# A graph kernel of four layers on eight cores: two 256-wide products of the last layer joined to one of 512, twelve column slots, and a new order on every engine

## The chip, the cores and the metric

The kernel runs on the 8 cores of one Trainium2 chip. Each core takes 4 of the 32 graphs and works alone; nothing passes between cores. The metric is the device time in microseconds of the slowest core, the median over runs. TensorE (PE) multiplies and transposes into PSUM, VectorE (DVE), ScalarE (ACT) and GpSimd (POOL) do the rest, and SyncE (SP) issues nearly all DMAs. PE's clock has two levels, 1.2 and 2.4 GHz; a granted clock of 1.00 is the upper one.

## The reference

x is (32, 256, 256), adj (32, 256, 256) with entries 0 and 1. Four layers, each on the layer norm of x followed by a relu, each added to x:

```python
h = relu(layernorm(x)); x = x + L0(h, adj, W_qk, W_v)   # softmax over nodes of sum((q k^T / 8) * adj), times v
h = relu(layernorm(x)); x = x + L1(h, adj, adj, Wq, bq, Wk, bk, Wv, bv, Wo, bo, 256)  # 8 heads, scores * (adj + adj), softmax, Wo
h = relu(layernorm(x)); x = x + L2(h, adj, W, b)        # adj @ (h W + b) / number of neighbours
h = relu(layernorm(x)); x = x + L3(h, adj, Wv, bv, aw, ab, Wk, bk)

# L3:
Xw = X @ Wv + bv
e = leaky_relu(Xw @ aw[:d] (over columns) + Xw @ aw[d:] (over rows) + ab, 0.2)
alpha = A * exp(e); T = alpha / (rowsum(alpha) + 1e-12)
H = X @ Wk[0] + bk[0] + (T @ X) @ Wk[1] + bk[1] + (T @ T @ X) @ Wk[2] + bk[2]
return relu(H)
```

## The kernel before, in words

A graph has 256 nodes and 256 features, so each of its matrices is two tiles of 128 rows by 256 columns, and four graphs (g = 0 to 3) go through the layers interleaved. Exact products are made of two fp32r halves, a high and a low one (hi, lo), in three passes: hi x hi, hi x lo, lo x hi. One matrix product of 256 x 256 x 256 is therefore 12 matmuls, 8 in a step named `_mm` and 4 in a step named `_ml`.

The kernel names each piece of work a step: `turn3` transposes the normed x on PE, `xt3_hi` and `xt3_lo` read it out of PSUM as halves, and so on. The table `DUE` gives every step of every graph (and head) a number. `steps_in_order` sorts all steps by it, and each engine goes through that one list and issues those that are its own, in order. So `DUE` is the order on every engine. `OWNER` says for some steps which engine takes them, a letter for each graph (S is ACT, V is DVE, G is POOL). `FIRST_BANK` places each PE result in one of 8 PSUM banks, and a PE step waits until the step that `FREED_BY` names has read the bank's last content.

Layer 3 is computed from the right: xw2 = X Wk[2], xw1 = X Wk[1], xw0 = X Wk[0], then y1 = T xw2 + xw1 and hid = T y1 + xw0. The steps in order are `xw2_mm/_ml`, `e_bias`, `edge_mm`, `e_relu`, `e_exp`, `alpha` (times adj), `alpha_hi`, `alpha_lo` (halves of alpha), `y1_mm/_ml`, `a_inv` (1 / row sum), `y1`, `y1_hi`, `y1_lo`, `hid_mm`, then `hid_m0` and `hid_m1` (two matmuls each, they need `y1_lo`), `hid`, `x_out`, `store`. `xw1` and `xw0` copy their products from PSUM to SBUF (`rows`, `v_rows`), and `xw0_bias` adds `bk_row`.

Layer 1 (attention) works head by head: `scores` (8 matmuls for four heads), `masked` (DVE: scale, mask, row maximum, line 806), `neg` (POOL), `exp` (ACT, line 543), `heads_turn` (PE, four transposes), `pt` (copy of the transposed probabilities, ACT line 553 or DVE line 817), `context` (PE, 8 matmuls for four heads, line 1059). These two and `near_mm` multiply plain fp32, and the trace counts each such matmul twice. Probabilities lie in 6 row slots, transposed ones in 8 column slots: a `pt` of head number n (8 g + h) waits for the context of head n - 8.

Helper lines that stand in the rows: 925 transposes, 939 all fp32r products, 956 `w_all` and `edge_mm`, 988 the bias transpose, 1067 `r_turn` on PE; on DVE 608 `xw0_bias`, 661 low halves of weights, 684 the bias copy, 748 `w_own`, 753 `w_max`, 903 `y1_lo`, 912 `hid`; on ACT 496 high halves of weights, 507 `norm1`, 526 `w_exp`; on POOL 392 low halves.

## Time and profile before

| | us |
|---|---|
| median of 3 runs | 137.37 (137.35 to 139.74) |
| the profiled execution | 137.7 |
| its span on the slowest core (core 2) | 135.9 |
| spans of cores 1, 2, 4 (clock 0.979, 0.979, 0.980) | 135.7, 135.9, 135.8 |
| spans of cores 0, 3, 5, 6, 7 (clock 1.000, 0.992, 0.994, 0.995, 0.996) | 134.4, 134.1, 133.8, 134.3, 134.6 |
| PE busy | 128.1 (94%), 1130 matmuls |
| DVE busy | 120.1 (88%) |
| ACT busy | 89.1 (66%) |
| POOL busy | 68.4 (50%) |

The span runs from a core's first to its last instruction; the profiled execution's own time is 1.8 us more. A busy share is an average: read it by stretch. Matmuls overlap, so the duration of one is longer than the distance to the next, and what counts on a full PE is the distance from start to start.

### The profile page before, as it was taken

The page shows a single profiled execution, that of the slowest core. Times are in us where ns is not written, and L with a number is a line of the kernel's source. Part 1 is how long each engine was busy: PE and PEld are TensorE (multiplying, and loading weights), DVE is VectorE, ACT ScalarE, POOL GpSimd, SP SyncE. Part 2 cuts the span into 40 slices and gives each one's busy share as a digit, 9 for nine tenths or more (in the row PEclk, how much of TensorE's full clock was granted, in tenths as well). Part 3 has the DMA queues.
Part 4 walks back from the last instruction along what each step waited for, and adds up shares of the span by engine and source line. Part 5 has one row for each costly group of instructions (what it writes and reads, how often), then busy time and mean ns, then how long its engine had stood idle before and what let it go on. Part 6 is the DMA issues. An engine that isn't in the chain of part 4 may idle for free.

```text
span 135.9 us, 3412 instructions; the slowest of 8 cores (133.8 to 135.9 us)
## 1 busy us (share of the span) xinstructions
PE 128.1 (94%) x1130; PEld 117.0 (86%) x1130; DVE 120.1 (88%) x415; ACT 89.1 (66%) x250; POOL 68.4 (50%) x144
## 2 busy tenths in 40 slices
PE   5999999789999999999999999999999999999970
PEld 5998998689889986698869959969999999999850
DVE  1669999997979999899999989958999999979892
ACT  3115597967299987999999999915734271297400
POOL 2346428898699713259225581292616860271040
PEclk9999999959999999999999999999999999999996
DMA  3699882247600000000000000000000001101104
...
DMA packets 7672, 7.29 MB, mean 54 GB/s; under 512 B 740, under 2 KB 7528, under 8 KB 7656
## 3 DMA queue, kind: packets, MB, share of 16 engines
...
q8 instruction: 9, 0.15, 0.4%
...
q14 instruction: 7, 0.06, 0.2%
...
## 4 chain that ended last, share of the span: by engine, by line
PE 84%; DVE 9%; ACT 3%; issue 1%; POOL 0%; DVEq 0%; POOLq 0%
PE work L939 49%; PE work L925 15%; PE work L1044 6%; PE work L1059 6%; PE work L966 4%; PE work L1067 1%; DVE xt_hl L732 1%; PE work L956 1%; DVE stats L711 1%; ACT xt_hl L512 1%; PE work L1032 1%; DVE spare L912 1%; DVE x_odd L639 1%; DVE left_hl L903 1%; DVE w_k L661 1%
## 5 line engine op out<-in xcount | busy, mean ns | idle before, releaser
L543 ACT ACTIVATE heads<-heads,s_neg 128x256 f32<-128x256 f32 x64 | 32.0, 524 | 0.4 <-POOL s_neg L423 0.4
L806 DVE CUSTOM_DVE_ANT_0 heads<-work,adj_n 128x256 f32<-128x256 f32 x64 | 23.0, 417 | 1.3 <-PE work L1044 1.3
L939 PE MATMUL work<-w_h,xt_hl 128*128 128x256 f32 (+1 forms) x144 | 19.1, 283 | 0.0
L925 PE MATMUL work<-ident,heads 128*128 128x128 f32 x128 | 18.3, 276 | 0.0
L939 PEld LDWEIGHTS work<-w_h,xt_hl 128*128 128x128 f32 x144 | 17.8, 189 | 0.1
L939 PE MATMUL work<-w_v,xt_hl 128*128 128x256 f32 (+2 forms) x108 | 17.1, 305 | 0.0
L925 PEld LDWEIGHTS work<-ident,heads 128*128 128x128 f32 x128 | 14.2, 140 | 2.6 <-issue 2.2
L939 PEld LDWEIGHTS work<-w_v,xt_hl 128*128 128x128 f32 x108 | 15.0, 189 | 0.3 <-issue 0.2
L423 POOL TENSOR_SCALAR s_neg<-s_top 128x2 f32<-128x2 f32 x32 | 6.6, 216 | 15.3 <-DVE s_top L806 15.2
L939 PE MATMUL work<-left_hl,adj_hl 128*128 128x258 f32 (+1 forms) x96 | 13.7, 287 | 0.4 <-ACT left_hl L591 0.3
L543 ACT ACTIVATION_READ_ACCUMULATOR heads<-heads,s_neg 128x1 f32 x64 | 13.9, 217 | 0.0
L939 PEld LDWEIGHTS work<-left_hl,adj_hl 128*128 128x128 f32 x96 | 12.2, 189 | 1.0 <-issue 0.5
L553 ACT ACTIVATE heads<-work 128x512 f32<-128x512 f32 x21 | 11.9, 612 | 0.8 <-PE work L925 0.8
L436 POOL TENSOR_TENSOR rstd<-var_eps,half 128x2 f32<-128x2 f32 x16 | 11.7, 732 | 1.3
L512 ACT ACTIVATE xt_hl<-work 128x512 fp32r<-128x512 f32 x12 | 7.0, 594 | 7.5 <-PE work L925 7.4
L392 POOL TENSOR_TENSOR left_hl<-spare,left_hl 128x256 fp32r<-128x256 f32 x8 | 6.0, 766 | 10.7 <-ACT left_hl L591 6.6
L435 POOL TENSOR_SCALAR var_eps<-moments 128x2 f32<-128x2 f32 x16 | 3.6, 222 | 15.3 <-DVE moments L716 14.7
L732 DVE SCALAR_TENSOR_TENSOR xt_hl<-work,xt_hl 128x512 fp32r<-128x512 f32 x12 | 8.1, 678 | 2.4 <-ACT xt_hl L512 2.4
L1044 PE MATMUL work<-k_cols,q_cols 32*128 32x256 f32 x128 | 9.2, 400 | 0.0
L711 DVE BATCH_NORM_STATS2 stats<-x_odd 128x6 f32<-128x256 f32 x24 | 8.9, 410 | 0.1
L939 PE MATMUL work<-xt_hl,w_k 128*128 128x256 f32 x48 | 8.2, 325 | 0.0
L1059 PE MATMUL work<-heads,v_rows 128*32 128x256 f32 x128 | 7.9, 383 | 0.0
...
## 6 DMA issues: line engine op xcount, KB each, us to landing
...
```

What stands on the lines that cost most here:

```text
L423: nc.gpsimd.tensor_scalar(s_neg[:, g, h], s_top[:, g, h], -1.0, 0.0, ALU.mult, ALU.add)\
L436: last = nc.gpsimd.tensor_tensor(rstd[:, g, n], var_eps[:, g, n], half[:, :], ALU.pow)
L512: nc.scalar.activation(flat(xt_hl[:, g, 0]), whole(f"turn{n}", g), ACT.Relu)\
L543: last = nc.scalar.activation(row_slot(g, h)[:, at], row_slot(g, h)[:, at], ACT.Exp, bias=s_neg[:, g, h, r:r + 1], accum_out=s_sum[:, g, r ...
L553: nc.scalar.activation(col_slot(g, h), whole("heads_turn", g, h), ACT.Copy).then_inc(signal(step, g, h), 1)
L711: last = nc.vector.bn_stats(stats[:, g, r], x_in(n, g)[:, r])
L732: nc.vector.scalar_tensor_tensor(out=flat(xt_hl[:, g, 1]), in0=whole(f"turn{n}", g), scalar=0.0, in1=flat(xt_hl[:, g, 0]).bitcast(F32), op ...
L806: last = nc.vector.tensor_tensor_reduce(row_slot(g, h)[:, r * N:(r + 1) * N], scores_ps(g, h)[:, r * N:(r + 1) * N], adj_n[:, g, r, :], SC ...
L925: last = nc.tensor.transpose(dst[:, k * 256 + r * P:k * 256 + (r + 1) * P], src(r, k), ident[:, :])
L939: last = nc.tensor.matmul(dst[:, r], lhs(p, k, r), rhs(q, k, r), start=begins, stop=ends)
L1044: last = nc.tensor.matmul(scores_ps(g, h * STRIPS + i)[:, r * N:(r + 1) * N], q_cols[at, g % 2, h, r * P:(r + 1) * P], k_cols[at, g % 2, h ...
L1059: last = nc.tensor.matmul(halves("context", g, N)[i * HD:(i + 1) * HD, h], v_rows[:, g, k, head * HD:(head + 1) * HD], col_slot(g, head)[: ...
```

## The change

The products of layer 3 with Wk[1] and Wk[0] become one. Their weights lie side by side in `w_h10` (512 columns), a step `xw1_mm` of 8 matmuls and `xw1_ml` of 4 writes a pair of banks (one bank of 512 columns for each half of the nodes), and `xw0_mm`, `xw0_ml` are gone. `xw1` reads the left half of the pair and `xw0` the right half, `xw0` after `xw1`.

The column slots are 12 in place of 8. The four new ones lie on `w_v`, `a_w` and `edge_rows`, which are used up by then; the first `pt` of each waits for `edge_dots` and `tail_rows`.

All of `DUE`, most of `OWNER` and `FIRST_BANK` are new. The core of the diff:

```diff
-COL_RING = 8
+COL_SLOTS = 8
+COL_RING = 12
...
-    "alpha": "VGGV", "alpha_hi": "SSVS", "alpha_lo": "VVVV", "xw1": "SSSS", "y1_hi": "VVSS", "y1_lo": "VVVG",
-    "xw0": "VVVS", "xw0_bias": "VVGV", "norm0_a": "V",
+    "alpha": "GGGV", "alpha_hi": "SVVS", "alpha_lo": "GGGG", "xw1": "SSSS", "xw0": "VSSS", "xw0_bias": "GGVG",
+    "y1_hi": "SSSS", "y1_lo": "GVVV", "norm0_a": "V",
...
-WIDE = ("v0_mm", "xw2_mm", "y1_mm", "hid_mm")
+WIDE = ("xw1_mm", "v0_mm", "xw2_mm", "y1_mm", "hid_mm")
...
+        w_h10 = sb("w_h10", [P, 2, KT, 2 * D], F32R)
+        w_hl.update(h1=w_h10[:, :, :, 0:D], h0=w_h10[:, :, :, D:])
...
+        more_cols = [flat(w_v), flat(a_w), flat(edge_rows[:, 0:2]), flat(edge_rows[:, 2:4])]
+
         def col_slot(g, h):
-            return p_cols[:, (g * H + h) % COL_RING]
+            at = (g * H + h) % COL_RING
+            return p_cols[:, at] if at < COL_SLOTS else more_cols[at - COL_SLOTS]
...
+                    if COL_SLOTS <= at < COL_RING:
+                        act.wait_ge(*done("edge_dots", 0, 2))
+                        act.wait_ge(*done("tail_rows", 0))
...
                 if step == "xw0":
-                    act.wait_ge(*done("xw0_ml", g))
+                    act.wait_ge(*done("xw1_ml", g))
+                    act.wait_ge(*done("xw1", g))
                     act.wait_ge(*done("context", g, 1))
-                    nc.scalar.activation(v_rows[:, g], halves("xw0_mm", g, D), ACT.Copy).then_inc(signal(step, g), 1)
+                    nc.scalar.activation(v_rows[:, g], halves("xw1_mm", g, 2 * D)[:, :, D:], ACT.Copy).then_inc(signal(step, g), 1)
...
                 for name, n, layer, width in (("v0", None, 0, D + 2 * Q0), ("v1", 2, 1, D), ("xw2", 5, 3, D + 2),
-                                              ("xw1", 6, 3, D), ("xw0", 7, 3, D)):
+                                              ("xw1", 6, 3, 2 * D)):
...
+                        if name == "xw1":
+                            pe.wait_ge(*done("split_lo", n + 1))
```

What the order becomes is shown at three places. The first is DVE where layer 0 ends, from a low half of adj (`adj_hl`) through the statistics of graph 0 for layer 1 (`BN_STATS`), `w_own` of graph 1 (the `ISA` rows) and `xt0_lo` of graph 3 to the next `w_own`. Before:

```order
L868 TENSOR_TENSOR adj_hl<-adj_t,adj_hl 128x512
L711 BN_STATS stats<-x_odd 128x6 x2
L684 COPY bias_col<-work 128x4
L748 ISA rows,w_col<-work,qk 128x64
L748 ISA w_col 128x1
L748 ISA rows,w_col<-work,qk 128x64
L748 ISA w_col 128x1
L750 RECIPROCAL near_inv<-work 128x2
L716 BN_AGGR moments<-stats 128x2 x2
L732 SCALAR_TENSOR_TENSOR xt_hl<-work,xt_hl 128x512
L661 TENSOR_TENSOR w_n<-heads,w_n 128x512
L753 TENSOR_REDUCE w_neg<-work 128x1
```

DVE now, from the scaling `x1` of graph 0 (`x_odd`) on:

```order
L648 SCALAR_TENSOR_TENSOR x_odd<-work,w_prob,x_even 128x256 x2
L877 CAST adj_hl<-adj_t 128x512
L720 BN_STATS stats<-x_odd 128x6 x2
L757 ISA rows,w_col<-work,qk 128x64
L757 ISA w_col 128x1
L757 ISA rows,w_col<-work,qk 128x64
L757 ISA w_col 128x1
L759 RECIPROCAL near_inv<-work 128x2
L725 BN_AGGR moments<-stats 128x2 x2
L741 SCALAR_TENSOR_TENSOR xt_hl<-work,xt_hl 128x512
L762 TENSOR_REDUCE w_neg<-work 128x1
L670 TENSOR_TENSOR w_n<-heads,w_n 128x512
```

The low half of adj is replaced by a high one (a cast), the bias copy (`bias_col`) has gone further down, and `w_max` (`w_neg`) has moved ahead of the low half of `w_n`.

The second place is the end of attention. ACT before, from graph 3's last exps on (`L543` is exp, two operations a head, `L553` a `pt` copy, `L559` `c_hi`, `L565` `h_hi`, `L568` `u_hi`):

```order
L543 ACTIVATE heads,s_sum<-heads,s_neg 128x256 x4
L565 ACTIVATE left_hl<-spare 128x2x256
L543 ACTIVATE heads,s_sum<-heads,s_neg 128x256 x2
L559 ACTIVATE left_hl<-spare 128x2x256
L553 ACTIVATE heads<-work 128x512
L543 ACTIVATE heads,s_sum<-heads,s_neg 128x256 x6
L568 ACTIVATE xt_hl<-work 128x512
L553 ACTIVATE heads<-work 128x512 x3
L512 ACTIVATE xt_hl<-work 128x512
```

ACT now (the same steps are `L548`, `L561`, `L567`, `L573`, `L576`, and `L564` is `r`):

```order
L548 ACTIVATE heads,s_sum<-heads,s_neg 128x256 x8
L567 ACTIVATE left_hl<-spare 128x2x256
L548 ACTIVATE heads,s_sum<-heads,s_neg 128x256 x2
L573 ACTIVATE left_hl<-spare 128x2x256
L548 ACTIVATE heads,s_sum<-heads,s_neg 128x256 x2
L561 ACTIVATE heads<-work 128x512
L548 ACTIVATE heads,s_sum<-heads,s_neg 128x256 x2
L576 ACTIVATE xt_hl<-work 128x512
L561 ACTIVATE heads<-work 128x512 x4
L564 ACTIVATE rows<-work 128x512
```

The last run of copies is four long and not three, and `r` and a norm follow it directly. PE before in that place (`L1059` is context, `ident,rows` is `r_turn`, `w_n` is x3 of graph 1):

```order
L925 MATMUL work<-ident,heads 128x128 x8
L939 MATMUL work<-w_n,xt_hl 128x256 x8
L1059 MATMUL work<-heads,v_rows 32x256 x16
L925 MATMUL work<-ident,spare 128x128 x4
L1067 MATMUL work<-ident,rows 128x128 x4
L939 MATMUL work<-w_n,xt_hl 128x256 x4
L939 MATMUL work<-w_h,xt_hl 128x256 x8
```

PE now:

```order
L952 MATMUL work<-w_o,left_hl 128x256 x4
L938 MATMUL work<-ident,heads 128x128 x8
L1082 MATMUL work<-ident,rows 128x128 x4
L1074 MATMUL work<-heads,v_rows 32x256 x16
L952 MATMUL work<-w_n,xt_hl 128x256 x12
L938 MATMUL work<-ident,spare 128x128 x4
L952 MATMUL work<-w_o,left_hl 128x256 x8
```

`r_turn` of graph 3 now stands ahead of its context, and x3 of graph 1 behind it.

The third place is the end. PE before, from the `xw2` products (258 wide, `w_h`) of graph 3 on (`left_hl,adj_hl` 258 wide is y1, 256 wide is hid, 128x128 is `edge_mm`):

```order
L939 MATMUL work<-w_h,xt_hl 128x258 x12
L939 MATMUL work<-left_hl,adj_hl 128x256 x4
L956 MATMUL work<-ident,e_bias 128x128 x2
L939 MATMUL work<-w_h,xt_hl 128x256 x20
L939 MATMUL work<-left_hl,adj_hl 128x258 x24
L939 MATMUL work<-w_h,xt_hl 128x256 x4
L939 MATMUL work<-left_hl,adj_hl 128x256 x24
```

PE now:

```order
L952 MATMUL work<-w_h,xt_hl 128x258 x12
L952 MATMUL work<-left_hl,adj_hl 128x258 x4
L969 MATMUL work<-ident,e_bias 128x128 x2
L952 MATMUL work<-w_h,xt_hl 128x512 x12
L952 MATMUL work<-left_hl,adj_hl 128x256 x12
L952 MATMUL work<-left_hl,adj_hl 128x258 x24
L952 MATMUL work<-left_hl,adj_hl 128x256 x24
```

The four narrow matmuls of `xw0_ml` between y1 and hid are gone, the joined product stands ahead, and graph 1's hid (12) has moved behind it. DVE before, from the row sums of the last y1 on (`L639` is y1, `L903` `y1_lo`, `L608` `xw0_bias`, `L912` hid, `L917` `x_out`):

```order
L895 TENSOR_SCALAR a_inv<-work 128x2
L896 RECIPROCAL a_inv<-a_inv 128x2
L639 SCALAR_TENSOR_TENSOR spare<-work,a_inv,rows 128x256 x2
L903 TENSOR_TENSOR left_hl<-spare,left_hl 128x2x256
L608 TENSOR_TENSOR v_rows<-v_rows,bk_row 128x256 x2
L912 SCALAR_TENSOR_TENSOR spare<-work,a_inv,v_rows 128x256 x2
L917 SCALAR_TENSOR_TENSOR x_even<-spare,x_odd 128x256 x2
L912 SCALAR_TENSOR_TENSOR spare<-work,a_inv,v_rows 128x256 x2
L917 SCALAR_TENSOR_TENSOR x_even<-spare,x_odd 128x256 x2
```

And DVE now:

```order
L907 TENSOR_SCALAR a_inv<-work 128x2
L908 RECIPROCAL a_inv<-a_inv 128x2
L648 SCALAR_TENSOR_TENSOR spare<-work,a_inv,rows 128x256 x2
L915 TENSOR_TENSOR left_hl<-spare,left_hl 128x2x256 x2
L925 SCALAR_TENSOR_TENSOR spare<-work,a_inv,v_rows 128x256 x2
L930 SCALAR_TENSOR_TENSOR x_even<-spare,x_odd 128x256 x2
L925 SCALAR_TENSOR_TENSOR spare<-work,a_inv,v_rows 128x256 x2
L930 SCALAR_TENSOR_TENSOR x_even<-spare,x_odd 128x256 x2
```

`xw0_bias` of graph 3 has left DVE for POOL, and `y1_lo` of graph 3 has come from POOL to DVE, so two stand in a row.

## Rows read from the trace of the kernel before

**Rows 1.** the page: granted TensorE clock in tenths, 40 equal slices of the span

```profile
PEclk9999999959999999999999999999999999999996
```

**Rows 2.** cores: span and mean granted TensorE clock

```profile
core 0: 134.4 us, clock 1.000
...
core 2: 135.9 us, clock 0.979
...
core 4: 135.8 us, clock 0.980
```

**Rows 3.** windows of core 2: length, then busy us (x count) by engine, clock, DMA

```profile
50.00:90.00 40.00, 39.98 (x433) 33.12 (x436) 38.72 (x147) 37.94 (x131) 18.44 (x50) 1.00 0.01 2
90.00:120.00 30.00, 30.00 (x269) 29.22 (x258) 27.36 (x72) 12.58 (x24) 14.65 (x26) 1.00 0.03 10
```

**Rows 4.** chain that ended last, core 2: start us, us, what

```profile
28.50 5.52 PE work L939 x36
...
89.25 1.86 PE work L1059 x32
...
131.95 0.86 DVE spare L912 x2
```

**Rows 5.** chain that ended last, core 0

```profile
28.36 4.29 PE work L939 x36
...
130.33 0.87 DVE spare L912 x2
```

**Rows 6.** timeline of PE, core 2, 19 to 29 us: start us, us, instruction

```profile
20.84 0.22 PE L988 MATMUL work<-ident,bias_in 4*128 4x4 f32 x1
...
26.49 0.63 PE L925 MATMUL work<-ident,spare 128*128 128x128 f32 x4
27.81 0.69 PE L956 MATMUL work<-ident,w_col 128*128 128x128 f32 x2 [0.69 <-ACT xt_hl L512]
```

**Rows 7.** timeline of DVE, core 2, 19 to 25 us

```profile
21.39 0.14 DVE L684 COPY bias_col<-work 128x4 f32<-128x4 f32 x1
...
22.54 0.68 DVE L661 TENSOR_TENSOR w_n<-heads,w_n 128x512 fp32r<-128x512 f32 x1
23.14 0.41 DVE L753 TENSOR_REDUCE w_neg<-work 128x1 f32<-128x256 f32 x1
```

**Rows 8.** timeline of ACT, core 2, 22 to 29 us

```profile
23.59 0.48 ACT L526 ACTIVATE spare<-work,w_neg 128x256 f32<-128x256 f32 x1 [0.98 <-DVE w_neg L753]
...
24.24 0.62 ACT L496 ACTIVATE w_h<-heads 128x512 fp32r<-128x512 f32 x1
...
25.26 1.09 ACT L507 ACTIVATE spare<-x_odd,mean_rstd,rstd 128x256 f32<-128x256 f32 x2
```

**Rows 9.** line 939 from 22 to 25 us: min/median/max ns, first and last start

```profile
L939 PE MATMUL work<-w_v,xt_hl x12: 335/336/419, 22.3 to 24.3; 128*128 128x384 f32 x12
```

**Rows 10.** line 939 from 92.1 to 96.4 us, same columns

```profile
L939 PE MATMUL work<-w_h,xt_hl x32: 276/276/358, 92.5 to 96.2; 128*128 128x256 f32 x20, 128*128 128x258 f32 x12
```

**Rows 11.** timeline of ACT, core 2, 84 to 92 us

```profile
87.15 1.60 ACT L553 ACTIVATE heads<-work 128x512 f32<-128x512 f32 x3
```

**Rows 12.** timeline of all engines, core 2, 121 to 136 us

```profile
127.21 0.63 PE L939 MATMUL work<-w_h,xt_hl 128*128 128x256 f32 x4
...
128.12 3.75 PE L939 MATMUL work<-left_hl,adj_hl 128*128 128x256 f32 x24 [0.28 <-ACT left_hl L591]
128.67 0.68 DVE L903 TENSOR_TENSOR left_hl<-spare,left_hl 128x512 fp32r<-128x512 f32 x1
...
129.27 1.31 DVE L608 TENSOR_TENSOR v_rows<-v_rows,bk_row 128x256 f32<-128x256 f32 x2
...
129.50 1.58 POOL L392 TENSOR_TENSOR left_hl<-spare,left_hl 128x256 fp32r<-128x256 f32 x2 [6.56 <-ACT left_hl L591]
130.50 0.86 DVE L912 SCALAR_TENSOR_TENSOR spare<-work,a_inv,v_rows 128x256 f32<-128x256 f32 x2
```

**Rows 13.** the page: costliest groups, count, busy us, mean ns of one, idle before

```profile
L543 ACT ACTIVATE heads<-heads,s_neg 128x256 f32<-128x256 f32 x64 | 32.0, 524 | 0.4 <-POOL s_neg L423 0.4
```

More of the change, by code:

```diff
@@ new lines @@
+    "w_all": (1572, 2136, 2369, 2696), "w_max": (1628, 2190, 2694, 2787), "w_exp": (1673, 2236, 2739, 2832),
[8 rows of a table added]
+    "masked": (3667, 3336, 3464, 3533, 3738, 3806, 4486, 4233, 4828, 4896, 5102, 5230, 5452, 5520, 5588, 5657, 5946,
+        6204, 6780, 6014, 6386, 6523, 6454, 6712, 7543, 7193, 7124, 7261, 7672, 7756, 7977, 8105),
+    "neg": (4092, 3545, 3561, 3624, 4155, 4076, 4578, 4346, 4919, 4988, 5193, 5322, 5593, 5612, 5680, 5748, 6080,
+        6295, 6872, 6205, 6478, 6614, 6546, 6804, 7634, 7284, 7216, 7353, 7763, 7901, 8068, 8197),
@@ new lines @@
+    "pt": (4453, 4173, 3970, 3985, 4897, 4502, 4981, 5041, 5170, 5654, 5605, 6146, 6491, 5998, 6143, 6083, 7183,
+        6652, 7436, 6591, 6909, 6937, 7387, 7485, 8526, 8280, 7611, 7916, 8174, 8477, 8624, 8575),
+    "tail_rows": (4197,), "edge_shares": (4554,), "edge_weights": (4638,), "e_const": (4652,),
+    "s_inv": (4964, 6333, 7329, 8452), "context": (4986, 5190, 6592, 6709, 7632, 7749, 8609, 8727),
+    "s_wide": (5004, 6366, 7369, 8484), "r_turn": (5147, 6453, 7464, 8566), "r": (5210, 6540, 7534, 8673),
@@ L584, in _ @@
                     act.wait_ge(*done("xw1_ml", g))
-                    nc.scalar.activation(rows[:, g], halves("xw1_mm", g, D), ACT.Copy).then_inc(signal(step, g), 1)
+                    nc.scalar.activation(rows[:, g], halves("xw1_mm", g, 2 * D)[:, :, 0:D], ACT.Copy).then_inc(signal(step, g), 1)
                 if step == "alpha_hi":
@@ L957, in across @@
                 return last
-            left_of = {"v0": "v0", "v1": "v1", "xw2": "h2", "xw1": "h1", "xw0": "h0"}
+            left_of = {"v0": "v0", "v1": "v1", "xw2": "h2", "xw1": "h1"}
             quiet = max(range(BANKS), key=lambda b: min(n for n, s in enumerate(PLAN) if b in [m[0] for m in banks_of(*s[1:])]))
@@ L1003, in _ @@
                         pe.wait_ge(*done(f"xt{layer}_hi", g))
-                        by_rows(name + "_mm", g, xt_hl[:, g], w_hl[left_of[name]], LEFT_FIRST[0], True, width)\
+                        by_rows(name + "_mm", g, xt_hl[:, g], w_h10 if name == "xw1" else w_hl[left_of[name]], LEFT_FIRST[0], True, width)\
                             .then_inc(signal(step, g), 1)
@@ L1009, in _ @@
                         pe.wait_ge(*done(f"xt{layer}_lo", g))
-                        by_rows(name + "_mm", g, xt_hl[:, g], w_hl[left_of[name]], LEFT_FIRST[1], False, width)\
+                        by_rows(name + "_mm", g, xt_hl[:, g], w_h10 if name == "xw1" else w_hl[left_of[name]], LEFT_FIRST[1], False, width)\
                             .then_inc(signal(step, g), 1)
```

74 lines of the change are left out of this document (32 added, 42 removed), and 67 rows, old and new, of tables (DUE, FIRST_BANK, FREED_BY).

## The prediction, made before the change was run

> **What bounds the kernel now.** First the cores and the clock. The reported time is that of the slowest core, and the cores fall into two groups: core 0 takes 134.4 us at clock 1.000, cores 2 and 4 take 135.9 and 135.8 at 0.98 [rows 2]. On core 2 the page's clock row dips to 5 tenths in its ninth slice, 27 to 31 us, before it falls at the end [rows 1]. There the chain of waits shows 36 products in 5.52 us where core 0 needs 4.29 [rows 4, 5], 1.23 us more, and the last chain piece on DVE stands at 131.95 against 130.33, 1.62 us more. So the reported time contains about 1.5 us of a half-clock spell that some cores get and others don't, right after the light stretch of PE in which layer 0 ends.
>
> Second, the windows. From 50 to 90 us PE is busy 39.98 of 40 us, and from 90 to 120 us 30.00 of 30 [rows 3]. The chain of waits is PE there. So from about 28 to 127 us time is the sum of PE's instructions, and an edit elsewhere pays only if PE would stall. ACT with 37.94 of 40 and DVE with 38.72 come close behind in attention [rows 3]: these are the engines that a new order can make late.
>
> Third, the two ends. Up to 28 us PE waits for ACT and DVE [rows 6 to 8]. After about 127 us a chain runs through PE, ACT, DVE and POOL [rows 12].
>
> The profiled execution took 137.7 us, with a span of 135.9 us, so 1.8 us lie around the span. The median of the runs is 137.37, and I take the change's sum from that.
>
> **The change part by part.** (a) Products. Per graph 24 products of 256 columns become 12 of 512. For 256 (and 258) columns 32 starts lie between 92.5 and 96.2 us [rows 10], 3.7 / 31 = 0.119 us from start to start, so the 24 cost 2.86 us. The trace has no 512, the nearest is 384: 12 starts from 22.3 to 24.3 us [rows 9], 2.0 / 11 = 0.182 us, one wait inside. By the durations, 336 against 276 ns, 128 columns more cost 0.060 us. From 256 to 512 that is 0.120, so 0.239 each and 2.87 for twelve: no gain. With the starts instead (0.063 per 128) it is 0.245 and 2.94, a loss of 0.08. At one column per cycle of the 2.4 GHz that clock 1.00 stands for, 256 columns more cost 0.107, so 0.226 and 2.71: a gain of 0.15. Between -0.15 and +0.08 I take -0.10, nearer the clock, because the start times hold a wait and have one decimal. For four graphs: **-0.4 us** (-0.6 to +0.3).
>
> A 384-wide product starts every 0.182 us [rows 9]. The Trainium skill, page "TensorE: Matmul & The Clock Gate", section "Back-to-back issue gap", gives about 131 ns for a 512-wide product in a stream of weight loads and products, against 216 ns for an isolated one. By 131 ns the twelve would cost 1.57 us and the four graphs would gain 5.2 us; by 216 ns 2.59 us and 1.1 us. The row of 384, already slower than 131 ns, speaks against the first, and it is 0.02 us above the same section's N / 2.4 + 2.5 ns at 384 columns (162.5 ns).
>
> (b) Where they stand. Before, the last four narrow products of graph 3's xw0 ran at 127.21 us [rows 12], in the hole in which PE waits for DVE and ACT to make y1: they cost nothing. Joined to xw1 they stand before the last y1 products, on the saturated stretch: 4 x 0.119 = **+0.5 us**. What hid them was that hole; it now stays empty. (0 to +0.5.)
>
> (c) Start. On DVE w_max of graph 1 moves ahead of the split of w_n: 22.54 to 23.14 us, 0.60, plus 0.07 for the bias copy at 21.39 that is now later [rows 7]. ACT sat idle 0.98 us for that w_max before 23.59 [rows 8]. It gets in return one weight conversion behind w_exp in place of ahead of it (0.5 by the distance of the one at 24.24 to norm1's forerunner, 0.62 by its length), and DVE's list has a cast for a longer subtraction just before. So norm1 at 25.26 [rows 8] moves by 0.1 to 0.3. On PE the 4x4 bias transpose, 0.22 us at 20.84, leaves the front of the last 384-wide group [rows 6, 9], for which norm1's forerunner on ACT (qk0) waits. turn1 at 26.49 should start 0.1 to 0.3 earlier. The next PE group, w_all of graph 3 at 27.81, waits for w_own on DVE, whose list ahead of it is shorter by one subtraction of about 0.7: the attention starts 0 to 0.3 earlier. I take **-0.2 us**.
>
> (d) Column slots and orders in attention. With 12 slots the copies of graph 1's first four heads no longer wait for graph 0's context, and the others wait for a context four heads older. PE never stalls there [rows 3], so this alone is worth 0; it only permits the new order. What the new order asks of ACT is dearer. Before, ACT's last three copies of graph 3 end at 87.15 + 1.60 = 88.75 us [rows 11]; graph 3's two context steps begin at 89.25 and take 1.86 [rows 4], the second, which needs the last copies, at about 90.2: 1.4 us of slack. In the change ACT makes one copy more in that place (1.60 / 3 = 0.53), and PE comes to context earlier, since eight products of x3 (0.95) moved behind it and r_turn's four transposes (at most the 0.63 of the four at 26.49 [rows 6]) ahead: 0.3 at least, 0.95 at most, and I take 0.5. The slack is 1.4 - 0.5 - 0.5 = 0.4 us. Cost 0; if cover is gone, the overshoot in full.
>
> (e) Halves on POOL. All four alpha_lo and three alpha are now POOL's: 1.58 us for such a pair [rows 12] against DVE's 0.68, 0.9 more each. For graph 3 the wait is that of its second y1 group. Ahead of it PE has 12 products of graph 1's hid, then 8 + 4 + 8 of y1: 32 x 0.119 = 3.8 us, for two POOL pairs of 3.2. Cost 0, up to +0.6 if the second pair starts late.
>
> (f) Tail. y1_lo of graph 3 was POOL's: 129.50 to 131.08 us, and PE's last four products could not start before that. DVE meanwhile added bk_row for graph 3, 1.31 us at 129.27, and began hid only at 130.50 [rows 12]. The owners are exchanged: y1_lo on DVE takes 0.68, so from 129.50 to 130.18 us, and hid of graph 2 starts there, 0.32 earlier. From 130.50 on DVE works without a gap to hid of graph 3 at 131.95, so this moves the end: **-0.3 us** (0 to -0.6). bk_row's sum for graph 3 is POOL's now and needed some 3 us later.
>
> Sum: -0.4 + 0.5 - 0.2 - 0.3 = -0.4 us, and the time is 137.37 - 0.4 = about **137.0 us**. The profiled execution would be 137.3.
>
> **The rivals.** (1) It gives back what it gains: the wide product costs exactly two narrow ones, and the start's gain is lost behind w_all. Then 137.37 + 0.5 - 0.3 = 137.6. For it speak the durations of 384 and 256 [rows 9, 10]. It is also the case in which the change does not do what it says.
> (2) The clock. All eight cores keep the full clock after the light stretch. Five of eight did, and then the slowest core would be of core 0's kind [rows 2], 1.5 us less: 135.4. Against it: three of eight fell, and the light stretch is as long as before.
> (3) A product of 512 columns costs PE hardly more than one of 256, as if the columns streamed behind the next weight load. At 0.119 us each the twelve cost 1.43, 1.4 less per graph, so 137.37 - 5.7 = 131.7, faster by 4%. Then 384 columns would not cost 0.06 us more than 256, as they do [rows 9, 10]. The Trainium skill's page "TensorE: Matmul & The Clock Gate", in its section "Back-to-back issue gap", points that way with its 131 ns.
> (4) Slower: ACT closes attention too late. Its place is the context group of graph 3, its slack 0.4 us; every head's exp that ACT is behind costs 1.0 us there (32.0 us for 32 heads [rows 13]). Beyond 0.4 + 0.4 us of lateness the change is slower than before. With 1.5 to 2 us late, 138.0 to 138.5. For it: ACT is 95% busy [rows 3]. Against it: ACT was as busy before, and PE did not stall.
>
> **How the numbers follow.** Forecast 0.62, rival 1 0.17, rival 2 0.09, rival 3 0.01, rival 4 0.08, anything else 0.03. The forecast's own range is 136.3 to 137.4. With rival 1, the low bound of (f) and the small side of rival 4 it is 135.9 to 137.9, which leaves out rival 2 and the far part of rival 4. 2% of the time is 2.7 us, about what a measurement of this kernel can tell from no change. Only rival 3 and a second clock loss reach it: faster 0.02, same 0.95, slower 0.03.
>
> **What would show it.** In the profile after: 12-wide groups of 512 columns at 0.226 to 0.245 us from start to start (a); no products between the last y1 group and hid (b); turn1 of graph 0 near 26.25 (c); no idle on PE before the context group of graph 3 (d) or before the last y1 group (e); DVE going from the second y1_lo of the tail straight into hid (f). Spans of 135.4 or so with clock 0.98 on some cores and about 134.0 with 1.00 on others. A PE idle of over half a microsecond between 30 and 127 us, or no core with the half clock, would make the prediction wrong.

## The result, and the profile after

The changed kernel takes 138.45 us (median of 8 runs, 138.08 to 138.91), the kernel before 137.59 beside it (8 runs, the first three among them). The ratio is 1.0075, 95% interval 1.004 to 1.0109. By the 2% bound that is no change, but it is a loss of 0.9 us where 0.4 us of gain were forecast, and 138.45 lies outside the range (135.9 to 137.9).

The reported time is again that of the slowest core plus 1.8 us. The view of cores, for the profiled execution of the changed kernel (138.29 us):

```profile
core 0: 134.9 us, clock 0.998
core 1: 135.2 us, clock 1.000
...
core 5: 136.5 us, clock 0.987
```

Core 5 has the half-clock spell that cores 2 and 4 had before [rows 2], seven cores don't. So two numbers describe a kernel here better than its median. The first is the mean span of the undisturbed cores, those with a mean clock of 0.989 or more (the others are called fallen), over all timed executions. It is 134.78 us for the changed kernel (39 cores of 8 runs, standard error 0.06) and 134.64 (31 of 6 runs) in a second set; for the kernel before it is 133.75, 133.79, 133.87 and 133.81 in four sets of 115 to 230 cores. The change costs these cores 0.9 us. The second number is how many cores have the spell, 35 to 39% in the changed kernel's two sets against 15 to 24% in the four of before. A fallen core ends 1.7 to 2.0 us later in either kernel, a few runs aside in which one fell further.

The slice row of the page shows the spell of core 5 where [rows 1] showed core 2's. The fall at the end of [rows 1] is not there:

```profile
PEclk9999999959999999999999999999999999999999
```

The windows of core 1 (length, busy us by engine with counts, clock, DMA) answer to [rows 3]:

```profile
50.00:90.00 40.00, 40.00 (x435) 33.00 (x435) 38.84 (x146) 38.83 (x128) 17.23 (x49) 1.00 0.01 2
90.00:120.00 30.00, 30.00 (x213) 27.72 (x212) 24.05 (x64) 17.12 (x34) 17.15 (x29) 1.00 0.03 10
```

PE does not stall there, though ACT is 0.9 us fuller than it was. The x4 copies of ACT that close attention and the context steps behind them (timelines of ACT and of PE, core 1) answer to [rows 11] and [rows 4]:

```profile
85.42 2.02 ACT L561 ACTIVATE heads<-work 128x512 f32<-128x512 f32 x4
```

```profile
86.76 1.93 PE L1074 MATMUL work<-heads,v_rows 128*32 128x256 f32 x32
```

The last copy ends at 87.44 and PE passes without a wait. The joined product, by its line, core 1, 118.6 to 121.5 us (duration min/median/max, first and last start):

```profile
L952 PE MATMUL work<-w_h,xt_hl x12: 393/398/470, 118.7 to 121.3; 128*128 128x512 f32 x12
```

The starts themselves, finer than this view prints them, are 233 ns apart in a group of four (0.932 us), against 113 ns for the narrow ones of the kernel before (0.453 us for four).

What is new stands in the tail. The number in brackets behind a step is its graph. PE of the changed kernel, core 1 (start, length, instruction, idle before it; the 36 are hid(1), y1(2) and y1(3)):

```profile
118.70 3.04 PE L952 MATMUL work<-w_h,xt_hl 128*128 128x512 f32 x12
121.58 4.66 PE L952 MATMUL work<-left_hl,adj_hl 128*128 128x256 f32 x36
127.76 0.47 PE L952 MATMUL work<-left_hl,adj_hl 128*128 128x256 f32 x2 [1.53 <-ACT left_hl L599]
```

1.53 us of idle stand ahead of hid_mm(2), where [rows 12] showed 0.28 behind four products of cover. DVE and POOL of the same core say what is late (`L897` is alpha, `L915` y1_lo, `L925` hid, `L930` x_out, `L907` a_inv; on POOL `L397` is alpha_lo, `L392` xw0_bias):

```profile
120.71 0.68 DVE L897 TENSOR_TENSOR spare<-spare,adj_t 128x512 f32<-128x512 f32 x1
121.31 1.24 DVE L915 TENSOR_TENSOR left_hl<-spare,left_hl 128x512 fp32r<-128x512 f32 x1
123.21 0.88 DVE L925 SCALAR_TENSOR_TENSOR spare<-work,a_inv,v_rows 128x256 f32<-128x256 f32 x2 [0.67 <-PE work L952]
124.01 1.69 DVE L930 SCALAR_TENSOR_TENSOR x_even<-spare,x_odd 128x256 f32<-128x256 f32 x2
125.62 0.15 DVE L907 TENSOR_SCALAR a_inv<-work 128x2 f32<-128x2 f32 x1
...
128.12 1.48 DVE L915 TENSOR_TENSOR left_hl<-spare,left_hl 128x512 fp32r<-128x512 f32 x2
129.51 0.87 DVE L925 SCALAR_TENSOR_TENSOR spare<-work,a_inv,v_rows 128x256 f32<-128x256 f32 x2
```

```profile
120.87 3.66 POOL L397 TENSOR_TENSOR adj_hl<-spare,adj_hl 128x256 fp32r<-128x256 f32 x4 [1.24 <-DVE adj_hl L852]
124.49 1.80 POOL L392 TENSOR_TENSOR v_rows<-v_rows,bk_row 128x256 f32<-128x256 f32 x2
```

y1_lo(1) at 121.31 takes 1.24 us, and the same line takes 0.7 apiece at 128.12, when POOL is done. x_out(1) at 124.01 takes 1.69 us for two instructions that otherwise take 0.75. The first stands beside POOL's alpha_lo(2), the second beside the end of alpha_lo(3) and xw0_bias(3). a_inv(2), the step from which y1(2), its casts and hid_mm(2) follow, starts only when x_out(1) is off DVE, 125.62.

### The profile page after: what moved, and what is told of

Read it like the earlier page. It is cut to its first block, busy times and chain, and to the rows that moved or that the text cites. A ratio compares the mean times of both kernels' runs of the same rounds, so it can differ in the third digit from the quotient of the medians.

```text
span 136.5 us, 3325 instructions; the slowest of 8 cores (134.3 to 136.5 us)
## 1 busy us (share of the span) xinstructions
PE 127.7 (94%) x1082; PEld 114.7 (84%) x1082; DVE 116.9 (86%) x407; ACT 94.3 (69%) x261; POOL 71.5 (52%) x147
## 4 chain that ended last, share of the span: by engine, by line
PE 85%; DVE 10%; issue 1%; ACT 1%; POOL 0%; DVEq 0%; POOLq 0%
PE work L952 49%; PE work L938 16%; PE work L1059 6%; PE work L1074 6%; PE work L979 4%; DVE x_even L930 2%; PE work L1047 1%; PE work L969 1%; DVE spare L925 1%; DVE spare L648 1%; PE work L1082 1%; DVE w_h L670 1%; DVE x_odd L648 1%; DVE w_o L666 1%; DVE xt_hl L741 1%
## 5 line engine op out<-in xcount | busy, mean ns | idle before, releaser
L548 ACT ACTIVATE heads<-heads,s_neg 128x256 f32<-128x256 f32 x64 | 31.8, 514 | 0.0
L815 DVE CUSTOM_DVE_ANT_0 heads<-work,adj_n 128x256 f32<-128x256 f32 x64 | 23.5, 417 | 2.3 <-PE work L1059 2.3
L952 PE MATMUL work<-w_h,xt_hl 128*128 128x258 f32 (+1 forms) x96 | 19.1, 342 | 0.0
L938 PE MATMUL work<-ident,heads 128*128 128x128 f32 x128 | 17.3, 276 | 0.0
L952 PEld LDWEIGHTS work<-w_h,xt_hl 128*128 128x128 f32 x96 | 14.6, 189 | 1.6
L548 ACT ACTIVATION_READ_ACCUMULATOR heads<-heads,s_neg 128x1 f32 x64 | 13.2, 207 | 0.0
L1059 PE MATMUL work<-k_cols,q_cols 32*128 32x256 f32 x128 | 9.2, 400 | 0.0
L397 POOL TENSOR_TENSOR adj_hl<-spare,adj_hl 128x256 fp32r<-128x256 f32 x8 | 7.1, 907 | 2.5 <-DVE adj_hl L852 2.5
L938 PE MATMUL work<-ident,spare 128*128 128x128 f32 x48 | 7.7, 286 | 0.0
L979 PE MATMUL work<-ident 128*128 128x128 f32 x29 | 6.3, 388 | 1.6 <-POOL ident L387 1.6
```

Of the source, the lines that this page charges most:

```text
L397: last = nc.gpsimd.tensor_tensor(dst[:, r, :], a[:, r, :], b[:, r, :], op)
L548: last = nc.scalar.activation(row_slot(g, h)[:, at], row_slot(g, h)[:, at], ACT.Exp, bias=s_neg[:, g, h, r:r + 1], accum_out=s_sum[:, g, r ...
L815: last = nc.vector.tensor_tensor_reduce(row_slot(g, h)[:, r * N:(r + 1) * N], scores_ps(g, h)[:, r * N:(r + 1) * N], adj_n[:, g, r, :], SC ...
L938: last = nc.tensor.transpose(dst[:, k * 256 + r * P:k * 256 + (r + 1) * P], src(r, k), ident[:, :])
L952: last = nc.tensor.matmul(dst[:, r], lhs(p, k, r), rhs(q, k, r), start=begins, stop=ends)
L979: nc.tensor.transpose(work[:, quiet, 0:P], ident[:, :], ident[:, :])
```

## The experiments

Times of one kernel differ by 0.3 us and by whether a core falls, so most readings go by the undisturbed cores (standard error 0.04 to 0.1) and by starts in the trace. "From start to start" below is the mean over the undisturbed cores of the profiled execution.

**The changed kernel again**

> The changed kernel as it is, timed on the same chip as the three that follow, so that differences of a few tenths can be read. Nothing but chance moves it: ratio to the kernel before 1.004 to 1.011, about +0.9 us, the slowest core at a mean granted clock near 0.987, the others near 1.0.

Median 139.20 (6 runs), ratio 1.0137 [1.0072, 1.0202] to 17 runs of the kernel before, above the 1.004 to 1.011 expected. Undisturbed cores 134.64. Its median lies high since three of its runs had a core at 0.975 or lower; the undisturbed cores agree with the first set within their errors.

**Narrow products in place of wide ones**

```diff
-by_rows("xw1_mm", g, xt_hl[:, g], w_h10, which, first, 2 * D)           # 12 x 512
+for half in range(2):                                                   # 24 x 256
+    at = slice(half * D, (half + 1) * D)
+    for r in range(2):
+        ... matmul(dst[:, r, at], xt_hl[...], w_h10[:, q, k, at], ...)
```

> Only the shape is undone: the joined product is issued as 24 matmuls of 256 columns into the halves of the same bank pair, left half first, in the same two places of the order; nothing else differs. Theory A (a 512-wide matmul costs slightly more than two of 256: 12 x 233.5 ns = 2.80 us in the changed kernel's trace against 24 x 113.5 ns = 2.72 us for such groups of the kernel before): each graph's products take 0.08 us less, 0.3 us in all, and the time falls by 0 to 0.4 us. Rival B (my forecast's term: 24 narrow cost 0.10 us more per graph): time rises by 0.4 us, and the groups take over 2.9 us.

The eight product groups of all graphs take 11.24 us together against 11.35 in the changed kernel: 0.10 us, 0.026 a graph. PE of core 2, at the place of the 12 wide ones above:

```profile
118.87 3.06 PE L966 MATMUL work<-w_h,xt_hl 128*128 128x256 f32 x24
```

Median 138.47, ratio 1.0107 [1.0069, 1.0145], undisturbed cores 134.61 (0.05). That is 0.1 below the changed kernel, as theory A's direction has it, and a third of its size, since narrow products don't start every 113 ns everywhere: in the group shown they start every 118 ns and gain nothing. Rival B (my forecast's term) would have needed +0.4. The shape is settled: a product of 512 columns costs what two of 256 cost, within 0.1 us over all four graphs.

**xw0_bias(3) on DVE**

```diff
-"xw0_bias": (9986, 10748, 11503, 12342),   "xw0_bias": "GGVG"
+"xw0_bias": (9986, 10748, 11503, 12660),   "xw0_bias": "GGVV"
```

> Only the owner and the place of xw0_bias(3) change: from POOL (beside DVE's x_out(1) and the denominators of graph 2) to DVE after y1_lo(2), as in the kernel before. Theory C (POOL and DVE slow each other: x_out(1) took 1.69 us where it takes 0.75, and a_inv(2) began late by that, leaving 1.53 us of PE idle ahead of hid_mm(2)): x_out(1) back to 0.7 to 1.0 us, the idle ahead of hid_mm(2) down by 0.4 to 0.9 us, the time down by 0.1 to 0.7 us (DVE gets 0.9 us more work behind it). Rival D (the hole ahead of hid_mm(2) is only the place where the four narrow matmuls are missing, its end is set by y1(2) whatever POOL does): x_out(1) still above 1.2 us or hid_mm(2) no earlier, time same or up to 0.9 us later because the bias now stands on DVE's path to the end.

x_out(1) takes 1.15 us, PE reaches hid_mm(2) 0.55 us sooner after y1_mm(2) (4.04 us from start to start, 4.58 in the changed kernel). But the last matmul to the end of the span grew from 4.21 to 4.84: DVE has y1_lo(3) and the bias one behind the other. Undisturbed cores 134.81 (0.10), median 138.59, ratio 1.0122 [1.007, 1.0173]. Theory C holds for the wait, rival D for the end. The bias, a pair from SBUF to SBUF, runs here with POOL idle (DVE, core 0):

```profile
128.72 0.75 DVE L617 TENSOR_TENSOR v_rows<-v_rows,bk_row 128x256 f32<-128x256 f32 x2
```

The same pair took 1.31 us in the kernel before, beside POOL's y1_lo(3) [rows 12].

**The last four right-half products in the wait**

```diff
+"xw0_ml": (None, None, None, 12442),          # graph 3's halves in a bank each
-"xw0": (9909, 10680, 11430, 12136),  "hid_mm": (0, 2, 4, 2)
+"xw0": (9909, 10680, 11430, 12509),  "hid_mm": (0, 2, 6, 2)
...                                            # and the edits of the two runs above
```

> On top of both edits (24 narrow matmuls; xw0_bias(3) on DVE) the last four right-half matmuls of graph 3 go back to their old place between y1_ml(3) and the hop products, with graph 3's two halves in a bank each, the copy xw0(3) after them. Theory E (0.47 us of work moved out of a stretch where TensorE waits into one where it never does): time falls by another 0.4 to 0.5 us against the second kernel with narrow matmuls, in all 0.8 to 1.3 us below the changed kernel, at or below the kernel before (ratio 0.996 to 1.002). Rival F (the tail's end is set by DVE's chain, and the copy xw0(3) and the bias, now late, stand in it): the 0.47 us come back as wait before hid(3), ratio still 1.003 or more.

Undisturbed cores 134.73 (0.06), median 138.47, ratio 1.0102 [1.0057, 1.0148]: nothing came of it. The four products left the stretch ahead of y1_mm(2), yet y1_mm(2) started at the same distance from the first products of attention (95.36 us, with narrow products alone 95.38). PE now waited in the products of hid(1), the weight loads 0.33 us, for y1_lo(1) of DVE. Theory E falls: that stretch of PE was full, but y1_lo(1) was as late. From the last matmul to the end it is 4.74 us (4.21 in the changed kernel), so rival F holds there: y1_lo(3) and the bias both stand on DVE.

**A fill ahead of w_all(3)**

```diff
 if step == "w_all":
+    if g == G - 1:
+        ...                                    # waits until the bank is free
+        for _ in range(8):
+            nc.tensor.transpose(<bank of k1_mm(0)>[:, 0:P], ident[:, :], ident[:, :])
     pe.wait_ge(*done("w_own", g))
```

> Adds eight 128x128 transposes of the identity, whose result is thrown away, between turn1(0) and w_all(3) at 25.7 to 27.5 us, where TensorE waits 1.15 us for the row sums of graph 3. Nothing else. Theory G (cores at granted clock 0.987 have the half-clock spell at 27.67 to 31.09 us because TensorE is lightly loaded just before; it costs such a core 1.8 us, and one of eight cores always has it): with the wait filled fewer or no cores fall, the median goes from 138.45 to 136.5 to 137.0 us, the undisturbed cores stay at 134.7. Rival H (the spell has another cause, the fill of 0.9 us is too little, or it comes at another place): 35 to 40% of the cores still at 0.987 and the median within 0.4 us of 138.45.

Median 137.23 of 12 runs, above the 136.5 to 137.0 expected, and not one of 96 cores fell. Ratio 0.9977 [0.9953, 1.0]. The undisturbed cores stand at 134.95 (0.04), slightly later than without the fill. The windows of 24 to 31 us show it, first the changed kernel's core 5, then core 0 with the fill (PE's busy time is the first after the length):

```profile
24.00:26.00 2.00, 1.47 (x13) 1.23 (x12) 2.00 (x5) 2.00 (x6) 2.00 (x3) 1.00 0.62 103
26.00:28.00 2.00, 0.85 (x7) 0.61 (x7) 2.00 (x11) 0.90 (x2) 1.64 (x3) 0.92 0.83 114
28.00:31.00 3.00, 3.00 (x16) 3.00 (x15) 2.93 (x10) 1.50 (x6) 2.78 (x7) 0.50 0.89 200
```

```profile
24.00:26.00 2.00, 1.57 (x14) 1.59 (x15) 2.00 (x5) 1.79 (x5) 1.82 (x2) 1.00 0.36 76
26.00:28.00 2.00, 1.74 (x16) 1.50 (x15) 2.00 (x12) 0.99 (x3) 1.76 (x4) 1.00 0.67 181
28.00:31.00 3.00, 3.00 (x27) 3.00 (x26) 2.93 (x10) 2.82 (x11) 2.72 (x5) 1.00 0.63 150
```

Between 26 and 28 us PE is busy 1.74 of 2 us in place of 0.85, and the clock stays at 1.00, 2.4 GHz, where it fell to 0.50, 1.2 GHz. Theory G is shown, rival H is out.

The change itself made this stretch lighter. The same window in the kernel before, core 2, which fell too:

```profile
26.00:28.00 2.00, 1.31 (x11) 1.06 (x11) 2.00 (x11) 1.47 (x3) 2.00 (x4) 0.94 0.31 51
```

PE was busy 1.31 us there and 0.85 us now, and the share of fallen cores went from 15 to 24% to 35 to 39%. That the one follows from the other is not shown: in the next run PE is busy 1.22 us in this window, and as many cores fall.

**k1_mm(0) ahead of w_all(3)**

```diff
-"k1_mm": (2718, 3310, 3943, 4542)
+"k1_mm": (2690, 3310, 3943, 4542)
```

> Only k1_mm(0) goes ahead of w_all(3) on TensorE, so that useful products, not a wait for the row sums of graph 3, stand behind turn1(0). Theory G: products start as soon as xt1_hi(0) is there, about 0.5 us earlier, the light stretch is shorter; undisturbed cores 0.2 to 0.5 us shorter, fewer cores at 0.987, median 136.3 to 138.0. Rival H: xt1_hi(0) is itself as late as the row sums, the products start where they did, nothing changes (138.2 to 138.7).

Median 138.17 of 12 runs, ratio 1.0101 [1.0051, 1.015]. The products start 0.4 us earlier (27.22), the first scores 0.2 us later (32.70), 35% of the cores fall, undisturbed cores 134.80. Neither theory's numbers came: the products were brought forward, but only from behind the wait, so the attention gained nothing.

**Both owners of the tail swapped back**

```diff
-"xw0_bias": "GGVG" (at 12342),   "y1_lo": "GVVV"
+"xw0_bias": "GGVV" (at 12660),   "y1_lo": "GVVG"
```

> The changed kernel with both owners of the tail as before: xw0_bias(3) on DVE after y1_lo(2), y1_lo(3) on POOL. The run with the bias alone on DVE took 0.55 us off TensorE's wait ahead of hid_mm(2) (1.70 to 1.14 us), but what follows the last matmul grew from 4.2 to 4.8 us, as DVE had both y1_lo(3) and the bias. Theory I (the two owners are one pair: DVE has room for one of them in the tail): undisturbed cores end at 134.1 to 134.4 us, 0.4 to 0.6 below the changed kernel's 134.7, the last matmul to the end 4.2 to 4.4 us. Rival J (POOL's y1_lo(3), 1.3 to 1.6 us where DVE needs 0.7, holds hid_mm(3)): TensorE waits another 0.3 to 0.6 us there and the undisturbed cores stay at 134.6 to 134.9.

Undisturbed cores 134.55 (0.04), median 138.19, ratio 1.0021 [0.9982, 1.0061]. The wait ahead of hid_mm(2) is 0.97 us on core 1, the last matmul to the end 4.39. Of theory I's 0.4 to 0.6 us only 0.1 to 0.2 came, and rival J's 134.6 to 134.9 was just missed too. Rival J's wait is there: PE waits again inside hid(3) for POOL's y1_lo(3), and from hid_mm(2) to the last matmul it takes 3.26 us (2.98 in the changed kernel).

**The same with the four in the wait**

> The same owners, 24 narrow matmuls, and the last four right-half matmuls of graph 3 in the wait again: the whole tail's parts as in the kernel before, under the changed kernel's order for everything ahead of it. Theory I with E: last matmul near 129.8 us (as with the four in the hole alone), end 4.25 us later, undisturbed cores 133.9 to 134.2, at or below the kernel before on the same chip plus 0.2. Rival (idle comes back ahead of y1_mm(2), where the same kernel with the other owners waited 0.37 us for POOL's alpha_lo(2)): undisturbed cores 134.4 or more.

Undisturbed cores 134.49 (0.09), median 138.31, ratio 1.0045 [1.0028, 1.0062]. The rival is right. Its trace names what holds the products of hid(1) (weight loads of PE, core 1; `L921` is y1_lo here):

```profile
122.64 1.96 PEld L958 LDWEIGHTS work<-left_hl,adj_hl 128*128 128x128 f32 x16 [0.33 <-DVE left_hl L921]
```

That is y1_lo(1), 1.22 us long on DVE, beside POOL's alpha_lo(2).

**The kernel before with the fill**

> The kernel before with the same eight thrown-away transposes ahead of w_all(3). Theory G (the half-clock spell is set off by the light stretch and decides the slowest core): no core falls to 0.98, the median goes from 137.5 to 135.6 to 136.0 us, which is where the kernel before stands when none of its cores falls (135.61 to 136.38 in the runs shown here). Theory K (the changed kernel's real loss is behind k1_mm(0), 0.9 to 1.2 us, and its earlier start in the first profile was chance): k1_mm(0) starts at 27.4 to 27.8 us here as in the changed kernel, and from it to the last matmul it takes 101.9 us against 103.05. Rival: it starts at 28.1 as in the first profile.

Median 136.13 of 13 runs (135.82 to 138.47) against 137.49 of the kernel before, ratio 0.9938 [0.9902, 0.9974]. 2 of 104 cores fell, both in the profiled execution, where turn1(0) came only at 27.1 and 27.4 us on them (25.7 to 26.5 on the others); theory G had said none, and 135.6 to 136.0 us. Undisturbed cores 133.87, unmoved. It is the fastest kernel of this study, faster than both. Theory K holds too: k1_mm(0) starts at 27.74, not at 28.09 as in the first profile, so the half microsecond by which the first profile of the kernel before started later was mostly chance; from there to the last matmul it takes 101.95 us, and 103.06 in the changed kernel.

**POOL out of the tail**

```diff
-"alpha_lo": "GGGG" (graph 2 at 11965),  "xw0_bias": "GGVG",  "y1_lo": "GVVV"
+"alpha_lo": "GGVV" (graph 2 at 12011),  "xw0_bias": "GGVV",  "y1_lo": "GVVG"
```

> The changed kernel with xw0_bias(3) on DVE, y1_lo(3) on POOL, and alpha_lo of graphs 2 and 3 on DVE (graph 2's behind y1_lo(1)), so that POOL does nothing from 120 to 127 us. Theory L (POOL's halves slow DVE: y1_lo(1) takes 1.24 us where it takes 0.68 alone, and POOL's own 1.83 instead of 1.43 to 1.54 a pair): y1_lo(1) at 0.7 us, y1_mm(2) no longer waits, a_inv(2) earlier, TensorE's wait ahead of hid_mm(2) 1.14 us or less, undisturbed cores at 134.1 to 134.4. Rival M (DVE has 1.4 us more work and reaches a_inv(2) and y1(2) just as late): wait ahead of hid_mm(2) as in the run with the swapped owners or longer, undisturbed cores 134.5 or more.

DVE of core 1:

```profile
121.42 0.68 DVE L915 TENSOR_TENSOR left_hl<-spare,left_hl 128x512 fp32r<-128x512 f32 x1
122.02 0.68 DVE L900 TENSOR_TENSOR adj_hl<-spare,adj_hl 128x512 fp32r<-128x512 f32 x1
...
124.54 0.75 DVE L930 SCALAR_TENSOR_TENSOR x_even<-spare,x_odd 128x256 f32<-128x256 f32 x2
125.21 0.15 DVE L907 TENSOR_SCALAR a_inv<-work 128x2 f32<-128x2 f32 x1
```

These durations are back at what they are alone, as theory L says. But a_inv(2) starts only 0.4 us earlier, since two instructions of 0.68 us more stand on DVE, and PE waits 1.20 us ahead of hid_mm(2) on this core. Undisturbed cores 134.66 (0.04), median 138.45, ratio 1.0105 [1.0068, 1.0141]. In wait and time this is rival M: it gives back what it gains.

**POOL out, and the four in the wait**

> The same with 24 narrow matmuls and the last four of graph 3 in the wait. Theory L with E: the 0.37 us that this version waited ahead of the hop products of graph 1 (for y1_lo(1) on DVE) goes, so the four moved matmuls now pay 0.4 us: undisturbed cores 133.7 to 134.1, level with the kernel before (133.8), median 137.5 to 138.0 with a fallen core in most runs. Rival M: no gain over the version with the swapped owners (134.5).

Undisturbed cores 134.28 (0.05), median 137.95, ratio 1.0095 [1.0056, 1.0133]. This is the first version in which the moved products pay, 0.4 us against the run just before, as expected, of which 0.1 can be the narrow shape. The 133.7 to 134.1 of theory L with E are missed: it stays 0.4 to 0.5 above the kernel before. The wait ahead of hid_mm(2) is 0.73 us behind the four.

**All of it with the fill**

> The same with the fill ahead of w_all(3). If G, L and E hold: no core at 0.987 and median 135.6 to 136.2 us, ratio 0.985 to 0.992 of the kernel before, faster than both kernels, and level with the kernel before plus fill. If L or E fails: 136.3 to 137.0.

Median 136.95 of 12 runs, ratio 0.9997 [0.9963, 1.0032], one core of 96 fell. Undisturbed cores 134.56 (0.04). The 135.6 to 136.2 us are missed, the case of a failing L or E (136.3 to 137.0) came. It is faster than the changed kernel by 1.5 us, slower than the kernel before with the fill by 0.8.

**x_out(1) behind y1(2)**

```diff
-"x_out": (11396, 11324, 12230, 12262, ...)
+"x_out": (11396, 11324, 12356, 12358, ...)     # the store with it
```

> The changed kernel with two numbers of the order changed: x_out(1), the last addition of graph 1 (two instructions of 256 columns, 0.75 us the pair alone, 1.69 us beside POOL), goes behind y1(2) on DVE instead of ahead of a_inv(2). Theory N (y1(2) is ready to be read 1.7 us after y1_mm(2) starts, but DVE comes 0.7 us later because x_out(1) stands ahead): a_inv(2) starts 0.6 to 0.8 us earlier, TensorE's wait ahead of hid_mm(2) falls from 1.70 to 0.9 to 1.1 us; as DVE has no pause up to the end, only 0.2 to 0.4 us of it reach the end, undisturbed cores 134.3 to 134.6. Rival O (the wait has another cause): hid_mm(2) starts as late, undisturbed cores 134.7.

DVE and PE of core 0:

```profile
124.74 0.16 DVE L907 TENSOR_SCALAR a_inv<-work 128x2 f32<-128x2 f32 x1 [0.74 <-PE work L952]
...
125.99 0.75 DVE L930 SCALAR_TENSOR_TENSOR x_even<-spare,x_odd 128x256 f32<-128x256 f32 x2
```

```profile
126.89 1.19 PE L952 MATMUL work<-left_hl,adj_hl 128*128 128x256 f32 x8 [0.73 <-ACT left_hl L599]
128.66 2.17 PE L952 MATMUL work<-left_hl,adj_hl 128*128 128x256 f32 x16 [0.58 <-DVE left_hl L915]
```

DVE now waits for PE, and a_inv(2) starts when y1 is there: theory N, the order on DVE made the rest of the wait. But 0.58 us of it come back eight matmuls later, since x_out(1) now stands ahead of y1_lo(2) on the same engine. Undisturbed cores 134.59 (0.06), in theory N's range, median 138.46, ratio 1.0104 [1.0026, 1.0182].

**x_out(1) behind y1(2), on top of all**

> All of it: 24 narrow matmuls, the last four in the wait, POOL out of the tail, the fill, and x_out(1) behind y1(2). Theory N: a_inv(2) 0.3 us earlier than without the last edit (134.3 undisturbed at 136.95 median): undisturbed cores 134.0 to 134.3, median 136.5 to 136.8. Rival P (nothing in the tail's DVE order is left to gain, the rest of the loss lies in work ahead): 136.9 to 137.1.

Undisturbed cores 134.69 (0.04), median 137.01, ratio 1.0015 [0.9975, 1.0055]. Rival P: moving x_out(1) gains nothing here.

**POOL's instructions cut short**

```diff
-tensor_tensor(dst[:, r, :], a[:, r, :], b[:, r, :], op)
+tensor_tensor(dst[:, r, 0:8], a[:, r, 0:8], b[:, r, 0:8], op)   # alpha_lo(2), alpha_lo(3), xw0_bias(3)
```

> Leaves work out: alpha_lo of graphs 2 and 3 and xw0_bias(3), all on POOL, do 8 of their 256 columns, so the low part of the attention of these graphs and the bias of graph 3 are mostly missing. DVE's, ACT's and TensorE's work and all orders are those of the changed kernel. Theory L (POOL's halves slow DVE's instructions that read and write SBUF alone): y1_lo(1) 0.68 us instead of 1.24, x_out(1) 0.75 instead of 1.69, y1_lo(2) and (3) as before; wait ahead of hid_mm(2) 0.7 to 1.0 us shorter; undisturbed cores 133.8 to 134.1, 0.6 to 0.9 below the changed kernel: the price of sharing. Rival Q (DVE is slow there for another reason): durations as in the changed kernel, undisturbed cores 134.5 or more.

DVE of core 5, the rows that answer to those of the changed kernel:

```profile
120.81 0.69 DVE L916 TENSOR_TENSOR left_hl<-spare,left_hl 128x512 fp32r<-128x512 f32 x1
122.54 0.88 DVE L926 SCALAR_TENSOR_TENSOR spare<-work,a_inv,v_rows 128x256 f32<-128x256 f32 x2 [1.03 <-PE work L953]
123.33 0.75 DVE L931 SCALAR_TENSOR_TENSOR x_even<-spare,x_odd 128x256 f32<-128x256 f32 x2
124.15 0.16 DVE L908 TENSOR_SCALAR a_inv<-work 128x2 f32<-128x2 f32 x1
```

```profile
126.31 3.45 PE L953 MATMUL work<-left_hl,adj_hl 128*128 128x256 f32 x24 [0.75 <-ACT left_hl L600]
```

Undisturbed cores 133.86 (0.05): 0.86 us below the changed kernel (134.72 over both its sets) and level with the kernel before. Median 137.69, ratio 1.0052 [1.0014, 1.0089], with 40% of the cores fallen. No instruction of DVE, ACT or TensorE was touched. From y1_mm(2) to hid_mm(2) it is 3.80 us from start to start, 0.78 less than in the changed kernel and exactly the kernel before's, which has four products more in it. POOL's results also come earlier here, but no product waited for them in the changed kernel. Theory L is shown, rival Q is out: what POOL's three steps take from DVE is as large as the whole net loss. In this order of the steps it is also about the most that another place for them could bring, as this kernel does them almost for free.

## Why the prediction was wrong, step by step

The forecast was -0.4 us, the undisturbed cores show +0.9. Two steps account for it: (e), whose cost was put at 0 and is 0.9 us, and (a), whose gain of 0.4 us is a loss of 0.1.

(a) Products, -0.4: wrong, by 0.5. They cost +0.1 in all. The spacing of 0.233 us lies inside my 0.226 to 0.245; the narrow one, which I had at 0.119 from starts read off to a tenth, over a group with products of 258 columns and a switch of work in it, is 0.113 in most groups and 0.118 in others. The 256 columns more cost 0.120 us, just what the durations of [rows 9] and [rows 10] had said; the gain came from taking 0.107 us for them, nearer the clock than the rows. Of the Trainium skill's figures on the page "TensorE: Matmul & The Clock Gate", section "Back-to-back issue gap", the 216 ns lie nearer to the measured 233 than the 131 ns, and the measurement decides.

(b) The moved products, +0.5: four narrow ones measure 0.453 us, as costed. But the run with them moved back gained nothing, because y1_lo(1) on DVE was as late as PE. They pay 0.3 to 0.4 us only once POOL is out of the tail.

(c) Start, -0.2: one size in it was wrong. turn1(0) came 0.56 us earlier, not 0.1 to 0.3 (25.93 on core 5 against 26.49 [rows 6], both fallen). But w_all(3) waited longer behind it, on core 5:

```profile
25.93 0.63 PE L938 MATMUL work<-ident,spare 128*128 128x128 f32 x4
27.70 0.69 PE L969 MATMUL work<-ident,w_col 128*128 128x128 f32 x2 [1.15 <-DVE near_inv L759]
```

So k1_mm(0) starts at 27.60 on average, 0.5 before the kernel before's first profile and 0.14 before its second, the one with the fill. As the changed kernel's own two profiles differ by 0.3 (27.60, 27.27), the 0.2 us are neither shown nor refuted. "The light stretch is as long as before", said against rival 2, is wrong: it became lighter.

(d) Attention, 0: right. PE runs through, the closing copies of ACT are in time, and rival 4 did not come.

(e) Halves on POOL, 0 (up to +0.6): this is the step that failed. I asked whether POOL's 3.2 us would be in time for the y1 products behind them, and they were (PE passes from y1_mm(2) into y1_ml(3) with no wait of its own). I did not ask what POOL does to DVE meanwhile. y1_lo(1) grew by 0.56 us and x_out(1) by 0.94 us, and a_inv(2) stands behind x_out(1) on DVE. The sign stood in my own rows: xw0_bias(3) took 1.31 us on DVE beside POOL's y1_lo(3) [rows 12], and takes 0.75 us alone.

(f) Tail, -0.3: from hid_mm(2) to the last matmul PE needs 2.98 us where it needed 3.46, and DVE goes straight from y1_lo into hid as forecast. Of these 0.5 us the exchange of owners gave 0.3: with both owners swapped back it takes 3.26. But xw0_bias(3), which I called "needed some 3 us later", stands on POOL beside x_out(1). The run with the bias alone taken off POOL shows it: 1.69 to 1.15 us.

As a sum, from the first products of attention to the last matmul: 101.88 before, 103.06 after. 0.87 come ahead of y1_mm(2) (0.45 the moved four, 0.1 the width, about 0.2 y1_lo(1) beside POOL by the cut-short run, the rest not broken down), 0.79 between y1_mm(2) and hid_mm(2), and -0.48 behind it. With the measured (a) and (e) the forecast's own sum becomes -0.4 + 0.5 + 0.9 = +1.0 us, against +0.9 measured.

My own sign of a wrong prediction, an idle of over half a microsecond on PE between 30 and 127 us, came: core 1 stood from 126.23 us on.

Of the rivals none had the mechanism. Rival 1 (137.6) had the products nearly right and no term for what POOL takes from DVE. Rival 2, the clock, was given 0.09 for no core falling. In the changed kernel every one of 14 executions had a fallen core; with the fill none fell, and the median was 137.23, not 135.4, for the loss in the tail stayed. Rival 3 is out by the line of 512-wide products. The sign was missed since the list of what could be slower held only ACT being late and POOL being late, not one engine slowing another.

Two sentences of the forecast on the clock stand: the spell follows the light stretch, and about 1.5 us hang on it (1.7 to 2.0 in the runs). What was not said is that it can be paid off for 0.9 us of thrown-away work in a wait.

Open: why the version with POOL out of the tail and the four products back in the wait (134.28) stays 0.4 to 0.5 above the kernel before. Its trace has 0.33 us more ahead of y1_mm(2), 0.45 more from there to hid_mm(2) and 0.19 less behind it. The order numbers of attention and of layer 3's first two graphs are still the new ones in it, and no run takes them apart.
